# Reordering TensorE's small products around three norms of a fused two-layer AdaLN block

## The diff under test

In the first norm, the two products of the modulation stand ahead of the centred product, the load of the root's table ahead of the square, and the three `fill` products behind the modulation and one at the norm's end are left out. Behind attention there is one `fill` product fewer (`TAIL_CLOCK`). The lists of counts lose the entries that are no longer used. In the second norm, the first three modulation products take the place of three `fill` products in the wait for the squares, and there are two `fill` products fewer behind. In the last block, the first two bias products go into the wait of the Mamba norm in place of two `fill` products, the last two to where the first two were, with VectorE's addition further ahead; the mask's transposes stand before the fourth `w1` product.

```diff
-FILL = (2, 3, 2, 3)
-START_FILL = (8, 3, 2, 0, 3)
-TAIL_CLOCK = 3
+FILL = (2, 2, 1)
+START_FILL = (8, 0, 2, 2)
+TAIL_CLOCK = 2
...
-TAIL_FILL = (1, 1, 2, 4, 1, 1, 1)
+TAIL_FILL = (1, 1, 2, 2, 1, 1, 1)
...
+            nc.scalar.preload_act_table(ACT.Sqrt)
             act.wait_ge(s_d, 1)
             nc.scalar.activation(SQ[:, :], d_ps[:, 0:n], ACT.Square).then_inc(s_sq, 1)
-            nc.scalar.preload_act_table(ACT.Sqrt)
...
             fill(nc, g, fill_ps[:, :], START_FILL[0])
-            pe.wait_ge(w.s_x, 16)
-            pe.wait_ge(s_small, 16)
-            nc.tensor.matmul(d_ps[:, 0:n], g.center[:, :], w.X0[:, :], start=True, stop=True).then_inc(s_d, 1)
             pe.wait_ge(s_silu, 1)
             pe.wait_ge(a.s_shift_scale, 16)
             for v in range(2):
                 mm = nc.tensor.matmul(mp0[:, v, :], wmod[:, 0, v * P:(v + 1) * P], wide(st[:, 0, :], P), start=True, stop=True)
             mm.then_inc(s_first, 1)
-            fill(nc, g, fill_ps[:, :], START_FILL[1])
+            pe.wait_ge(w.s_x, 16)
+            pe.wait_ge(s_small, 16)
+            nc.tensor.matmul(d_ps[:, 0:n], g.center[:, :], w.X0[:, :], start=True, stop=True).then_inc(s_d, 1)
...
-    b1_ps, br_ps = spaced(small[:, 256:256 + 56 * CH], 56), small[:, 484:484 + BLOCKS16]
+    b1_ps, br_ps = spaced(gates[:, 1, 256:256 + 56 * CH], 56), small[:, 484:484 + BLOCKS16]
...
         mm.then_inc(s_msz, 1)
         fill(nc, g, idle, TAIL_FILL[3])
+        biases(0, CH // 2)
         pe.wait_ge(s_wt, 1)
...
         pe.wait_ge(s_brs, 1)
-        biases(0, CH // 2)
+        biases(CH // 2, CH)
         fill(nc, g, ups[:, 0, :], TAIL_FILL[4])
...
         for c in range(CH):
+            if c == CH - 1:
+                pe.wait_ge(s_mk, 1)
+                for t in range(TS):
+                    mm = nc.tensor.transpose(mt_ps[:, t, :], MK[:, t, :], f.identb[:, :])
+                mm.then_inc(s_mt, 1)
             nc.tensor.matmul(h_ps[c], z.w1[:, c * P:(c + 1) * P], XN3[:, :], start=True, stop=False, skip_group_check=True)
-        biases(CH // 2, CH)
-        pe.wait_ge(s_mk, 1)
-        for t in range(TS):
-            mm = nc.tensor.transpose(mt_ps[:, t, :], MK[:, t, :], f.identb[:, :])
-        mm.then_inc(s_mt, 1)
...
-        dve.wait_ge(s_bias, 1)
+        dve.wait_ge(s_bias, 2)
...
         nc.vector.tensor_copy(D3[:, :], d3).then_inc(s_d3c, 1)
+        dve.wait_ge(s_bias, 3)
+        nc.vector.tensor_tensor(b1[:, :], f.b1[:, :], b1_ps[:, :, 0], ALU.add).then_inc(s_brs, 1)
...
-        dve.wait_ge(s_bias, 3)
-        nc.vector.tensor_tensor(b1[:, :], f.b1[:, :], b1_ps[:, :, 0], ALU.add).then_inc(s_brs, 1)
...
             nc.tensor.matmul(d_ps, g.center[:, :], w.X[:, :], start=True, stop=True).then_inc(s_d, 1)
-            fill(nc, g, acc[:, :], FILL[1])
+            modulation(0, 3)
             pe.wait_ge(s_sq, 1)
...
             mm.then_inc(s_ms, 1)
-            fill(nc, g, acc[:, :], FILL[2])
-            modulation(0, 3)
+            fill(nc, g, acc[:, :], FILL[1])
             pe.wait_ge(s_inv, 1)
...
             modulation(3, 6)
-            fill(nc, g, acc[:, :], FILL[3])
+            fill(nc, g, acc[:, :], FILL[2])
```

More of the change, by code:

```diff
@@ L1915, in tensor_program @@
             mm.then_inc(s_cross, 1)
-            fill(nc, g, fill_ps[:, :], START_FILL[2])
+            fill(nc, g, fill_ps[:, :], START_FILL[1])
             pe.wait_ge(s_inv, 1)
             over_features(r1_ps, R1)
-            fill(nc, g, fill_ps[:, :], START_FILL[3])
+            fill(nc, g, fill_ps[:, :], START_FILL[2])
             pe.wait_ge(s_inv, 2)
             over_features(r2_ps, R2)
-            fill(nc, g, fill_ps[:, :], START_FILL[4])
+            fill(nc, g, fill_ps[:, :], START_FILL[3])
         def gpsimd_program(pool):
```

## The computation

```python
mod = (_silu(L0_c) @ L0_wmod).reshape(2, 6, 1, -1)       # sa, ca, ga, sb, cb, gb; gates kept away from 0
h = _layernorm(x) * (1 + ca) + sa
x = x + ga * _L0_attn_ref(h, ...)                        # RMS norm, windowed attention, 16 heads
h = _layernorm(x) * (1 + cb) + sb
x = x + gb * _L0_ffn_ref(h, ...)                         # 64 experts, top 8, two shared
mod = (_silu(L1_c) @ L1_wmod).reshape(2, 6, 1, -1)
h = _layernorm(x) * (1 + ca) + sa
x = x + ga * _L1_attn_ref(h, ...)                        # two directions of Mamba2
h = _layernorm(x) * (1 + cb) + sb
# last block: the 4 best of 16 blocks of 32 hidden units, by a router
prob = jax.nn.softmax(xf @ w_router + b_router, axis=-1)
_, idx = jax.lax.top_k(prob, TOP_K)
mask = (idx[:, :, None] == jnp.arange(N_BLOCKS)[None, None, :]).any(axis=1)
h = jax.nn.relu(jnp.einsum('nd,ebd->neb', xf, w1b) + b1b[None])
y = jnp.einsum('neb,ebd,ne->nd', h, w2b, mask) + b2[None, :]
```

## The kernel as it stood

| What | Value |
|---|---|
| Median of three runs (lowest, highest) | 155.86 us (155.32, 156.62) |
| The profiled execution's own time, and its span | 156.48 us, 153.8 us |
| Spans of cores 0 to 7 | 151.9, 152.4, 152.9, 151.7, 153.8, 152.5, 152.2, 151.8 us |
| Granted TensorE clock of cores 0 to 7 | 1.000, 0.997, 1.000, 0.999, 0.989, 0.999, 1.000, 0.996 |
| Busy on core 4: PE, DVE, ACT, POOL | 94%, 59%, 55%, 54% |
| Clock on core 4, 11.00 to 17.30 us, 17.30 to 20.80 us, 20.80 to 24.00 us | 1.00, 0.63, 0.88 |
| In the chain of waits: three `fill` products in the second norm (from 61.95 us) | 0.65 us |
| In the chain of waits: the v product of the second pair (18.81 us), of the third (23.51 us) | 1.71 us, 0.86 us |
| Share of PE in the chain of waits | 79% |

### Profiler output for the unedited kernel

The page is one execution under the profiler, slowest core; times in us unless marked ns, Lnnn a source line. Parts: engine busy times, 40 slices in busy tenths (PEclk is TensorE's granted clock), DMA queues, the critical chain, the costliest instruction groups (busy, mean ns, idle before and its releaser), DMA issues.

```text
span 153.8 us, 3282 instructions; the slowest of 8 cores (151.7 to 153.8 us)
## 1 busy us (share of the span) xinstructions
PE 144.0 (94%) x1114; PEld 114.6 (75%) x1114; DVE 90.3 (59%) x317; ACT 84.8 (55%) x214; POOL 82.9 (54%) x136
## 2 busy tenths in 40 slices
PE   6997799999999999899999999999998999998982
PEld 2772456666798657699899999999996867776860
DVE  1358577788762521799555566566478446563741
ACT  3562248877665255799754665555434047971430
POOL 3026998888898540099998658766499000000000
PEclk9999869999999999999999999999999999999999
DMA  4999999985000004999800000000000000000001
GB/s 128 202 321 141 343 388 316 304 208 151 0 6 0 0 4 153 359 272 288 358 8 0 2 0 4 0 0 0 4 2 0 0 4 0 0 0 6 2 2 45
DMA packets 5974, 15.47 MB, mean 101 GB/s; under 512 B 2400, under 2 KB 3824, under 8 KB 5568
## 3 DMA queue, kind: packets, MB, share of 16 engines
q1 hardware_dynamic: 5808, 15.07, 33.2%
q10 hardware_dynamic: 144, 0.14, 0.5%
HBM read 15.08 MB, written 0.13 MB: 99 GB/s over the span
## 4 chain that ended last, share of the span: by engine, by line
PE 79%; DMA 7%; ACT 3%; SPq 3%; DVE 3%; issue 2%; DVEq 0%
PE own_acc L3171 13%; DMA own_wqk<-in_wqkp 7%; PE own_g_ps L2920 4%; PE own_s_bank L2109 3%; PE own_g_ps L2922 3%; PE own_g_ps L2921 3%; PE own_v_bank L2084 3%; PE own_u_ps L2921 3%; PE own_u_ps L2922 3%; PE own_u_ps L2920 3%; PE own_o_bank L2143 3%; PE own_pt_bank L2120 3%; PE own_q_bank L2076 3%; PE own_k_bank L2076 2%; PE own_v_bank L2154 2%; PE own_acc L1781 2%
## 5 line engine op out<-in xcount | busy, mean ns | idle before, releaser
L3013 ACT ACTIVATE own_SG<-own_g_ps 128x262 f32<-128x262 f32 x46 | 17.9, 390 | 20.0 <-PE own_g_ps L2922 19.9
L3029 POOL TENSOR_TENSOR own_eWL<-own_W_late,own_eWH 128x256 fp32r<-128x256 f32 x28 | 20.4, 736 | 9.9 <-ACT own_eWH L3007 9.8
L3139 DVE TENSOR_TENSOR own_TP<-own_SG,own_u_ps 128x262 f32<-128x262 f32 x34 | 14.5, 428 | 17.5 <-ACT own_SG L3013 17.5
L2920 PE MATMUL own_g_ps<-own_Hh,own_eWH 128*128 128x262 f32 x45 | 18.5, 410 | 0.7 <-ACT own_SG L3013 0.7
L3133 DVE TENSOR_TENSOR own_TP<-own_TP,own_rb_ps 128x262 f32<-128x262 f32 x44 | 17.6, 420 | 0.0
L3171 PE MATMUL own_acc<-own_TP,own_W_late 128*128 128x262 f32 x56 | 15.4, 388 | 0.5 <-DVE own_TP L3133 0.5
L3035 POOL TENSOR_TENSOR own_TP<-own_SG,own_TP 128x262 f32<-128x262 f32 x12 | 9.1, 800 | 10.2 <-ACT own_TP L3016 10.2
L2922 PE MATMUL own_u_ps<-own_Hl,own_eWH 128*128 128x262 f32 x45 | 12.8, 285 | 0.0
L2921 PE MATMUL own_u_ps<-own_Hh,own_eWL 128*128 128x262 f32 x45 | 12.8, 285 | 0.0
L2922 PE MATMUL own_g_ps<-own_Hl,own_eWH 128*128 128x262 f32 x45 | 12.8, 284 | 0.0
L2921 PE MATMUL own_g_ps<-own_Hh,own_eWL 128*128 128x262 f32 x45 | 12.8, 284 | 0.0
(11 more groups left out here) (372 smaller groups left out, 357.6 us busy)
## 6 DMA issues: line engine op xcount, KB each, us to landing
own_W_late<-in_wm SPq DMA_DIRECT2D x1, 3840.0 KB, 20.9
own_eW<-in_wm SPq DMA_DIRECT2D x2, 768.0 KB, 14.3
own_eW<-in_wm SPq DMA_DIRECT2D x1, 1536.0 KB, 19.5
own_W_late<-in_wm SPq DMA_DIRECT2D x1, 1536.0 KB, 8.5
own_wqk<-in_wqkp SPq DMA_DIRECT2D x1, 768.0 KB, 11.3
own_wc<-in_cws SPq DMA_DIRECT2D x1, 768.0 KB, 15.4
own_wv<-in_wv SPq DMA_DIRECT2D x1, 512.0 KB, 9.8
own_wo<-in_wo SPq DMA_DIRECT2D x1, 512.0 KB, 8.3
```

The source lines that it names most:

```text
L2920: nc.tensor.matmul(out, high, moving_high, start=start, stop=False, skip_group_check=True)
L3013: nc.scalar.activation(SG[:, c % SGS, :], g_ps[:, c % GATES, :], ACT.Silu).then_inc(s_silu, 1)
L3029: nc.gpsimd.tensor_tensor(e.WL[:, c % SPLIT_SLOTS, :, :], loaded(c, slice(0, 2)), e.WH[:, c % SPLIT_SLOTS, :, :], ALU.subtract).then_inc(e ...
L3139: nc.vector.tensor_tensor(TP[:, c % RING, :], SG[:, c % SGS, :], u_ps[:, c % UPS, :], ALU.mult).then_inc(s_late, 1)
```

## On the chip

Faster: a run takes 1.0% less time than it did.

The kernel after the change took 154.3 us (median of 6 runs, 153.76 to 157.62); the kernel before took 155.69 us (median of 6 runs, 155.32 to 156.62). The ratio is 0.9895, with a 95% interval of 0.9853 to 0.9938: 1.6 us less, and by the interval between 1.0 and 2.3 us.

The account below looks back on a forecast made before the run. At each of three places a chain through a norm sets the pace, delayed by TensorE's queue; experts are bound by TensorE. 155.86 - 0.6 (second norm) - 0.75 (last block) = 154.5 us, 8 chances in 10 between 153.2 and 155.7.

Parts of the forecast that it names:

- Last block: Mask's transposes start right behind the third `w1` product, their copy overlaps the fourth, moved biases cost nothing: 0.75 us less.
- Second norm: Fewer products ahead of the norm, the spreading product and the router's product; all of it kept through the experts: 0.6 us.
- One fill less ahead of the norm: Second norm: one fill fewer ahead of it gives at most 0.2 us, as three fills take 0.65 us.
- The work ahead of the spreading product: Second norm: spreading starts behind three modulation products, reciprocal ready 60.03 us, start 60.45; moving these into the squares' wait: 0.4 us.
- Two fills fewer ahead of the router's product: Second norm: `wH` ready at 62.28 us, router's product starts at 62.44 behind three fills; two go: 0.15 us more.
- First norm: Worth 0: attention's wait for the second part of `wqk`, 0.91 us, grows by what the norm gains.
- the norm's own gain: First norm: its end moves ahead by perhaps 0.7 us, an estimate, since the square root's inputs come earlier.
- The risk that I had named: Attention: longer wait for `wqk` lets TensorE's clock fall on more cores or for longer; another 1.6 us gives 156.1 us.

## Looking back

### Why the prediction was right, and the step of it that failed

The prediction was 154.5 us, within 153.2 to 155.7, with the gain in the second norm and the last block and none in the first norm. Measured were 154.3 us, ratio 0.9895 (0.9853 to 0.9938), 1.6 us less where 1.35 were forecast. The total came out, but one of three places was judged wrong. That it came out so closely is in part luck: the other two places gave 0.13 us less than forecast, against some 0.5 us that were missed in the first norm, and the median of 154.3 us holds one execution in which a core ran its first 16 us at half rate (153.96 us without it).

**The main cause.** In the second norm and in the last block, TensorE's queue held products that nothing was waiting for ahead of the one that the chain needed, and the change takes them from there. Traces before and after give 0.52 us from the residual's end to the experts' first SiLU (7.41 to 6.89 us) and 0.70 us from the first `w1` product to the output transfer (6.44 to 5.74 us), on every core that ran undisturbed. The experts (58.53 and 58.55 us) and the Mamba stage between them are as long as before. That is 1.22 us of the 1.6; the remainder agrees with the first norm, below. The time of the slowest core does not show a part by itself (with the last block's part alone the ratio was 0.9979, 0.9934 to 1.0024), but the median of the eight cores' spans, averaged over the executions, does: it fell by 0.62 us (0.35 to 0.89) with the last block's part alone and by 0.98 us (0.77 to 1.17) with everything but the first norm's part. Whether the 0.24 us between 0.98 and 1.22 are given back somewhere or are scatter of the first norm stays open.

**Last block: forecast 0.75 us, measured 0.70.** The mechanism was right: the mask's transposes stood behind the fourth `w1` product and two biases for 0.86 us after the mask was ready, now 0.05 us. With the biases' move alone the stretch shortened by 0.38 us, with the transposes' move alone by 0.27 us (the biases were then in the way of the `sel` products), with both by 0.70 us. The transposes come 0.81 us sooner behind the mask, but from them to the first `sel` product now pass 0.84 us instead of 0.74: it starts 0.15 us behind the end of the copy instead of 0.05, probably behind the tail of the fourth product, which now runs there. The forecast had left that out.

**Second norm: forecast 0.6 us, measured 0.52.** Three terms stood in it; they add up to 0.75 us, and the forecast took 0.6 without saying which of them it cut. One fill less ahead of the norm: at most 0.2 forecast, 0.22 measured (from the residual's end to the centred product 0.38 and then 0.17 us; no kernel had this alone). The work ahead of the spreading product: 0.4 forecast, 0.36 measured up to that product, of which 0.30 arrive at the experts. Two fills fewer ahead of the router's product: 0.15 forecast, 0.01 measured at most. I had taken the 0.16 us between the end of `wH` (the normed input that the router reads) and that product for a queue, but with all three fills in place it was 0.16 us and with one, and TensorE idle ahead of the product, 0.15: it is the hand-over from VectorE to TensorE. The three fills (0.65 us) just fitted into that wait, which is why the chain of waits named them. And it was not the place of the modulation products that mattered: with them left where they were and only two fills taken out, the spreading product started 0.07 us behind the reciprocal, against 0.06 with the whole change.

**First norm: forecast 0, and this step failed.** The step was "attention soon stands 0.91 us for the second part of `wqk`, so the wait grows by what the norm gains". It was read from core 4, the slowest core and the one with the dip of the clock. On the other seven cores attention took 44.59 to 44.62 us and had no such wait. Over all traces, attention took over 44.7 us on 3 of 48 cores with the old first norm and on 3 of 15 undisturbed ones with the new one, so the earlier norm may meet the transfer more often (the counts are too small to tell), but as an exception. Elsewhere the gain passes through. From the SiLU of the constants to the norm's end it took 7.11 us with the old order (48 cores of six traces) and 6.56 us with the new (15 cores of two); counted from the start, 11.48 and 11.03 us. That is some 0.5 us, and with 1.22 it makes 1.7 us. The forecast had put the norm's own gain at 0.7 us and named the square root's inputs. What came earlier was the scale column, the first of them: 2.04 us behind the SiLU's start with the old order, 1.50 with the new, because the modulation products no longer stand behind the centred one (on core 4 they followed it by 0.55 us). From there to the norm's end it is 5.06 us in both, so the earlier table load and the moved and missing fills brought nothing that the traces show. The time did not show the gain by itself: with the first norm changed alone the ratio was 0.9977 (0.9946 to 1.0008), with all but the first norm 0.9966 (0.9913 to 1.0018). The median core's span fell by 0.26 us (0.04 to 0.46) with the first norm changed alone. So the traces and this interval both speak against a share of 0, but its size is the least certain of the three, between some 0.3 and 0.5 us.

**The risk that I had named** (a longer wait for `wqk` lets the clock fall, 156.1 us) did not come true in the traces. Its mechanism is real: the two cores that took 46.60 and 47.23 us over attention both had a wait for `wqk` and then a granted clock of 0.50; both ran the old first norm. TensorE's rate did cost the changed kernel one execution in another place: one core of it ran at half rate up to 16 us and ended 4.0 us behind the next one (157.62 us, where the others took 153.76 to 155.05). All 48 traced cores with the old first norm, and 15 of 16 with the new one, had their full rate by 7.3 us. The new first norm has fewer fills in its first microseconds; whether that had a part in it one case cannot tell, and no run here settles it.

The chain of waits of one core was what misled. It said "DMA own_wqk 7%" truly, for the core that ended last in one execution. The metric is the slowest of eight, but which core that is changes from run to run, and the common part of all eight is what a change of the program moves.

The Trainium skill, in "Perfetto Trace Analysis", section "Optimization Strategy", advises to find the gaps of the engine in question and which semaphore each gap waits for. The traces agree, with one addition that they show: the losses here of 0.42 and 0.86 us were not gaps. TensorE was busy through them, with fills and biases, and what stood still was VectorE's finished result, with nobody reading it.

### What to carry to other kernels

Where an in-order engine feeds a chain of small steps, compare the end of each input with the start of the product that reads it: what exceeds the usual hand-over (0.05 to 0.16 us here) is work that stands in the wrong place, also when the engine looks fully busy. It costs time only where the late product is on the chain: in the first norm before, on core 4, the first spreading product stood 0.36 us behind its reciprocal (now 0.05 us), and the norm behind the scale column was no shorter without that. Fills ahead of a needed product are free only if they are through when it could start anyway, the hand-over included (here three of them, 0.65 us, were). Before a wait is called the limit, look for it on the other cores: one seen on one core of eight does not swallow what is gained ahead of it on the rest. Where the slowest core is a matter of chance, compare the median of the cores' spans beside the time.

### What the runs showed of the hardware

**The granted clock reads 1.00 at the start, where TensorE runs at half rate.** In every trace the first seven fills start 0.40 to 0.43 us apart, the later ones 0.22 us (three took 0.65), while the views of the profile give a granted clock of 1.00 from the start: 1.2 GHz and then 2.4 GHz by the durations. The traces hold no record of the clock ahead of the rise to the full rate, and the views print 1.00 there. The first record stands at 5.8 us on core 4 of the changed kernel, at 6.1 us on core 5 and at 16.3 us on core 3, and the durations change where it stands; over all other cores of the eight traces it lies between 3.9 and 7.2 us, at a moment that differs by core. These are the first norm's rows on cores 4 and 5 of the changed kernel:
```profile
4.53 0.20 ACT L1869 ACTIVATE own_st<-small 128x2 f32<-128x2 f32 x1 [2.07 <-DMA small<-in_small]
...
4.85 1.15 PE L1895 MATMUL own_mp<-own_st,own_wmod 128*128 128x128 f32 x4
...
5.83 0.71 PE L1899 MATMUL own_w0d_ps<-own_X,small 128*128 128x324 f32 x2
...
6.04 0.16 DVE L1938 TENSOR_SCALAR first<-own_mp 128x1 f32<-128x1 f32 x1 [4.72 <-PE own_mp L1895]
```
```profile
4.59 1.06 PE L1895 MATMUL own_mp<-own_st,own_wmod 128*128 128x128 f32 x4
...
5.44 1.06 PE L1899 MATMUL own_w0d_ps<-own_X,small 128*128 128x324 f32 x2
...
6.54 0.44 ACT L1872 ACTIVATE own_w0SQ<-own_w0d_ps 128x324 f32<-128x324 f32 x1 [1.17 <-PE own_w0d_ps L1899]
```
The centred product took 0.71 us on one core and 1.06 on the other, up to 1.42 with the old order. With the new order it need not be through when the scale is needed. The Trainium skill ("TensorE: Matmul & The Clock Gate", section "Seeing it yourself") warns that the recorded clock events are unreliable on trn2. Here the events that are recorded fit the durations (5.8, 6.1 and 16.3 us); what misleads is the 1.00 shown ahead of the first of them.

**After an idle stretch the record does show it.** Core 5 of the kernel with the transposes' move alone, by stretches (us, busy time of PE, PEld, DVE, ACT and POOL with their instructions, granted clock, DMA share, GB/s): TensorE had stood 0.74 us for GpSimd up to 15.44 us, stood another 1.48 us for `wqk` in the first of these stretches, and then ran at 0.51 and 0.50, the 1.2 GHz level.
```profile
15.60:17.80 2.20, 0.72 (x17) 0.55 (x15) 0.49 (x1) 0.98 (x4) 2.12 (x4) 1.00 0.99 196
17.80:19.50 1.70, 1.70 (x4) 1.29 (x5) 0.61 (x3) 0.00 (x0) 1.21 (x3) 0.51 1.03 383
19.50:21.00 1.50, 1.50 (x3) 0.51 (x3) 1.23 (x5) 0.00 (x0) 1.14 (x2) 0.50 1.07 426
```
A wait of 1.16 us at the same place, behind 0.74 us for GpSimd, did not lower the clock on core 4 of the kernel with the first norm's part alone: it was granted 1.00 from 17.40 to 24.00 us, and the v product took 1.02 us, where it took 1.91 us behind the wait of 0.91 us on core 4 of the kernel before. Which waits lower the clock is thus not settled by these runs.

**A table load costs its 1.28 us and no more.** In the second norm of the changed kernel on core 4, the load begins 0.02 us behind ScalarE's copy of the modulation, and SiLU begins 0.02 us behind the load:
```profile
61.13 0.16 ACT L3001 ACTIVATE mod<-own_rb_ps 128x6 f32<-128x6 f32 x1
...
61.31 1.28 ACT L3002 ACT_TABLE_LOAD   x1
...
62.61 0.39 ACT L3013 ACTIVATE own_SG<-own_g_ps 128x262 f32<-128x262 f32 x1
```
The Trainium skill ("ScalarE: Activation LUTs", section "What ACT_TABLE_LOAD costs") has 1.28 us for the load and another 1.38 us for a drain with it. The load agrees; the drain does not show here, where 1.32 us separate the two operations, and the measurement decides.
